# Sums over destinations by four spans of four tiles, 40 lanes each, in place of two spans of eight tiles, 76 lanes each

### What does this kernel compute?

```python
# layer 0
msgs = x[src] * (deg_inv_sqrt[src] * deg_inv_sqrt[dst])[:, None]
x = _layernorm(x + segment_sum(msgs, dst, n))
# layer 1: each edge has its own weights, made from its features
h = relu(edge_feat @ W1 + b1)
w = (h @ W2 + b2).reshape(e, 4, 8, 8)
s, v = x[:, :8][src], x[:, 8:].reshape(n, 8, 3)[src]
m0 = ALPHA * (einsum('ei,eio->eo', s * sh0, w_000) + C110 * einsum('eim,em,eio->eo', v, sh1, w_110))
m1 = ALPHA * (einsum('ei,em,eio->eom', s, sh1, w_011) + einsum('eim,eio->eom', v * sh0, w_101))
out = segment_sum(concat(m0, m1), dst, n) + self_interaction(x)
x = _layernorm(x + out)
```

### What does the change do?

The spans of a chunk become four of four tiles, the lanes of each 40. The halves in which a chunk's indices are loaded in the first layer, which had the same count as the spans, get a constant of their own; the constant HALVES inside the slower branch is renamed. Two small scratch tiles move, because they had lain in tiles whose sizes or uses change, and ScalarE waits for its own copy of before when it takes a unit's rows.

```diff
-SPC = 2
+SPC = 4
 TPS = TPC // SPC
-SW = 76
+HALVES = 2
+HALF = TPC // HALVES
+SW = 40
...
-        high = oh_all[0][:].rearrange("p t w -> p (t w)")[:, 0:DT]
+        high = sb("high", [P, DT])[:]
...
-        unit_rise = z_sq[:].rearrange("p g f -> p (g f)")[:, 3 * P - 32:3 * P - 32 + U]
+        unit_rise = z_row[:].rearrange("p g f -> p (g f)")[:, 2 * P + 64:2 * P + 64 + U]
...
-                    for v in range(SPC):
-                        a = chunk_tile(n) + v * TPS
+                    for v in range(HALVES):
+                        a = chunk_tile(n) + v * HALF
...
-                loads = SPC if layer == 0 else 1
+                loads = HALVES if layer == 0 else 1
...
                 if u >= 1:
                     act.wait_ge(s_placed, u)
+                    act.wait_ge(s_dsb, u)
                 act.activation(rows_u[:], ps_dense, ACT.Copy).then_inc(s_dsb, 1)
```

More of the change, by code:

```diff
@@ L405, in load_indices @@
                 if layer == 0:
-                    for v in range(SPC):
-                        a = chunk_tile(n) + v * TPS
-                        sp.dma_start(idx[k][:, v * TPS:(v + 1) * TPS],
-                                     src_d[a // TPC][:, a % TPC:a % TPC + TPS]).then_inc(s_idx[0][k], 16)
+                    for v in range(HALVES):
+                        a = chunk_tile(n) + v * HALF
+                        sp.dma_start(idx[k][:, v * HALF:(v + 1) * HALF],
+                                     src_d[a // TPC][:, a % TPC:a % TPC + HALF]).then_inc(s_idx[0][k], 16)
                 else:
@@ L710, in wide_sums @@
             def wide_sums(layer, rows, n, landed):
-                HALVES = TPC // 2
+                STEPS = TPC // 2
                 with pe.Fori(0, WIDES) as v:
@@ L717, in wide_sums @@
                         pe.wait_ge(s_msg, 2 * n + 2)
-                    for m in range(HALVES):
-                        pe.wait_ge(s_woh[layer], n * (WIDES * HALVES) + v * HALVES + m + 1)
+                    for m in range(STEPS):
+                        pe.wait_ge(s_woh[layer], n * (WIDES * STEPS) + v * STEPS + m + 1)
                         for t in range(2):
                             mm = pe.matmul(ps_wide[layer], rows[:, 2 * m + t, :], wide_oh[layer][:, t, :],
-                                           start=(m == 0 and t == 0), stop=(m == HALVES - 1 and t == 1))
+                                           start=(m == 0 and t == 0), stop=(m == STEPS - 1 and t == 1))
                         mm.then_inc(s_wmm[layer], 1)
-                pe.wait_ge(s_wmm[layer], (n + 1) * (WIDES * HALVES) + 1)
+                pe.wait_ge(s_wmm[layer], (n + 1) * (WIDES * STEPS) + 1)
                 pe.sem_inc(s_sum[layer], 1)
@@ L1127, in add_wide_sums @@
                     dve.wait_ge(s_wadd[layer], chain + 2 * v + 1)
-                    for m in range(HALVES):
-                        made = n * (WIDES * HALVES) + v * HALVES + m
+                    for m in range(STEPS):
+                        made = n * (WIDES * STEPS) + v * STEPS + m
                         dve.wait_ge(s_wmm[layer], made + 1)
```

### Where does the old version spend its time?

The page is one execution under the profiler, slowest core; times in us unless marked ns, Lnnn a source line. Parts: engine busy times, 40 slices in busy tenths (PEclk is TensorE's granted clock), DMA queues, the critical chain, the costliest instruction groups (busy, mean ns, idle before and its releaser), DMA issues.

```text
span 5242.1 us, 54873 instructions
## 1 busy us (share of the span) xinstructions
PE 3087.7 (59%) x20446; PEld 2016.5 (38%) x20446; DVE 2846.9 (54%) x4437; ACT 1302.7 (25%) x1563; POOL 2396.4 (46%) x2473
## 2 busy tenths in 40 slices
PE   5466666666666665555655555555556556655555
PEld 3344444444454443333333333333334333333333
DVE  8344444444454443555565555555656555655566
ACT  2344444444444451111111111111111111111111
POOL 2544444444344425555355534544445553555343
PEclk9787778877777787777777777777777777777777
DMA  2000000000000010000000000000000100000001
GB/s 47 9 8 9 8 8 7 9 8 9 7 8 9 9 23 14 21 18 18 16 19 21 19 16 18 18 18 18 20 18 19 21 18 16 19 21 19 14 20 26
DMA packets 187970, 84.78 MB, mean 16 GB/s; under 512 B 131337, under 2 KB 174153, under 8 KB 187721
## 3 DMA queue, kind: packets, MB, share of 16 engines
q0 software_dynamic: 78336, 40.26, 4.7%
q1 hardware_dynamic: 109385, 41.08, 3.5%
HBM read 76.34 MB, written 4.81 MB: 15 GB/s over the span
## 4 chain that ended last, share of the span: by engine, by line
DVE 28%; PE 28%; issue 25%; another core or an unknown queue 14%; ACT 4%; DVEq 1%; DMA 1%; SPq 0%; ACTq 0%
DVE stage L1388 9%; PE ps L862 7%; PE ps L749 6%; PE ps L706 6%; DVE prod_all L1378 4%; PE ps L764 4%; ACT room L555 3%; PE ps L855 3%; DVE prod_all L1207 2%; DVE prod_all L1372 2%; DVE oh L1095 2%; DVE room L1214 1%; DVE lane L1205 1%; PE ps L737 1%
## 5 line engine op out<-in xcount | busy, mean ns | idle before, releaser
L514 POOL DMA_INDIRECT xg<-x_table,idx x1664 | 1569.8, 943 | 1709.1 <-DVE stage L1362 985.2
L514 POOL DMA_INDIRECT xg<-scaled_x_table,idx x784 | 819.1, 1045 | 1060.8 <-issue 621.8
L862 PE MATMUL ps<-w2t,hT 128*128 128x256 f32 x3328 | 991.2, 439 | 329.2 <-issue 165.4
L1372 DVE TENSOR_TENSOR prod_all<-ps,stage 128x768 f32<-128x768 f32 x416 | 397.7, 956 | 1321.8 <-remote 718.9
L555 ACT ACTIVATE room<-ps 128x1089 bf16<-128x1089 f32 x720 | 827.6, 1199 | 1002.0 <-remote 594.8
L862 PEld LDWEIGHTS ps<-w2t,hT 128*128 128x128 f32 x3328 | 680.3, 215 | 857.0 <-issue 592.3
L749 PE MATMUL ps<-prod_all,lane 128*128 128x363 bf16 x2640 | 640.7, 357 | 598.6 <-DVE prod_all L1207 337.6
L706 PE MATMUL ps<-oh,stage 128*64 128x76 f32 x3328 | 349.8, 254 | 842.7 <-issue 642.5
L609 ACT ACTIVATE hT<-ps,b 64x512 f32<-64x512 f32 x416 | 284.0, 683 | 1995.5 <-remote 928.3
L1388 DVE TENSOR_REDUCE stage<-prod_all 128x192 f32<-128x1536 f32 x416 | 723.6, 1741 | 0.3 <-issue 0.3
L855 PE MATMUL ps<-efT,w 128*64 128x512 f32 x832 | 528.0, 713 | 175.2 <-issue 172.0
(11 more groups left out here) (144 smaller groups left out, 1393.1 us busy)
## 6 DMA issues: line engine op xcount, KB each, us to landing
efT<-in_efT SPq DMA_DIRECT2D x104, 256.0 KB
xg<-x_table,idx POOLq DMA_INDIRECT x1664
xg<-scaled_x_table,idx POOLq DMA_INDIRECT x784
sh<-in_sh SPq DMA_DIRECT2D x104, 32.0 KB
idx<-in_src SPq DMA_DIRECT2D x104, 8.0 KB
idx<-in_src SPq DMA_DIRECT2D x98, 4.0 KB
scaled_x_table<-room SPq DMA_DIRECT2D x2, 784.0 KB, 7.6
x_table<-x_sb SPq DMA_DIRECT2D x7, 224.0 KB, 4.4
```

The source lines that it names most:

```text
L514: pool.indirect_dma_start(rows[k][:, t, :], None, table, bass.IndirectOffsetOnAxis(ap=idx[k][:, t:t + 1], axis=0),).then_inc(s_g[layer][k] ...
L862: mm = pe.matmul(ps_w[j % 2][:, t, :], hT[j % 2][:, t * P:(t + 1) * P], w2t[:].rearrange("p c o i -> p (c o i)"), start=True, stop=True)
L1372: dve.tensor_tensor(prod[b][:, :, 0:3], ps_w[b][:, :, 0:3 * MUL * MUL].rearrange("p t (c o i) -> p t c o i", c=3, o=MUL), feat[k][:, cut]. ...
```

### How fast was the old version?

| what | value |
|---|---|
| median of 3 runs | 5263.36 us (5222.93 to 5267.98) |
| the profiled execution | 5244.01 us, span 5242.1 us |
| its granted TensorE clock, mean | 0.765 of full speed |
| busy, share of the span: PE / PEld / DVE / ACT / POOL | 59% / 38% / 54% / 25% / 46% |
| the chain that ended last: DVE / PE / issue / another core or an unknown queue | 28% / 28% / 25% / 14% |
| the instruction queues, q8 and q14 | 171 packets, 2.80 MB, and 78 packets, 0.64 MB |

### What happened to the run time?

Slower: a run takes 3.1% more time than it did.

The changed kernel took 5413.68 us, the median of 10 runs (5399.2 to 5424.07), against 5253.65 us before, also of 10 runs. The ratio is 1.0314, 95% interval 1.029 to 1.0338: 3.1% slower. The forecast was 5216 us with a range up to 5290 us.

A forecast was written before the change was run, and what follows sets the result against it. No engine's busy time was taken to bound the kernel, but chunk handovers with instructions or gathers arriving late. One-hots 50 + matmuls 30 - adds 33 = about 47 us off 5263.36 us: 5216 us, range 5145 to 5290.

The forecast's parts named there:

- The change touches neither: Both layers: late instructions or gathers, waits for issue (second 34.7%, first 10.6%) and unknown queue (7.6%, 23.8%), stay untouched.
- One-hot and adds, 0.67 us saved and 0.4 us added for a chunk: On VectorE: narrower one-hots take some 50 us off the path; four adds for two put 33 us on it.
- The matmuls, 30 us credited: On TensorE, a chunk's 32 passes: 0.6 us less, 92 us in all, a third credited because shorter matmuls wait longer.
- The way to the other side: Second layer: extra adds' instructions lengthen issue waits (about 1050 us) by 5%, savings vanish: about 5320 us; over 1% slower 0.14.

### Why was the prediction wrong?

**The main cause.** The two more adds stand ahead of the one-hot on VectorE. In the first layer they moved it 0.55 us later, and the narrower lanes made it shorter, so that it hardly ever holds up the issue of a gather any more. Before, it held up the third or fourth gather of nearly every chunk; 62 of that layer's 784 gather issues took over 1.2 us before and 13 after, and all of them together 819 us before and 761 us after. Without this break TensorE's results come late in half of the layer's 80 units: before it took a unit's rows, ScalarE sat idle 169.1 us in all, in place of 9.9 us. The first layer became 110 us longer (1834.0 to 1944.4 us).

Two runs tie the loss to this. With a GpSimd operation of about 0.6 us put between the second and the third gather of each chunk of the first layer, and all the work of VectorE and TensorE in place, ScalarE's idle time fell to 10.5 us, and the kernel went from 3.1% to 0.6% slower than before. With two of the four adds left out (and with them the sums of two spans), which brings the one-hot back onto a gather's issue, it was 0.6% faster. The second layer's 63 us are another matter, below.

In the first layer the one-hot reads both its operands, the relative destinations and the lanes, from SBUF; in the second the lanes lie in PSUM. Before the change, 49 of the first layer's gather issues began during a one-hot, and 48 of them took over 1.2 us; of the second layer's, 53 began during a one-hot, and none took over 0.95 us. The Trainium skill, "SBUF — State Buffer", section "SBUF: two separate sides", says that VectorE and GpSimd share one pair of SBUF ports, and that a VectorE instruction with two SBUF inputs holds it for its whole length against a GpSimd instruction that reads SBUF. By that rule the issue waits out the one-hot and then takes its usual time, and the trace agrees: a one-hot from 915.60 to 917.01 us, and an issue that ends at 917.89 us, 0.88 us later, where an undisturbed one takes 0.94 us.

**"The change touches neither" (the waits for issue and for an unknown queue).** This step failed. The forecast named the gathers as one of the things that bound the kernel, and then priced VectorE and TensorE as if they could not move them. The chain's share of issue stayed near 25%, but the unknown queue rose from 14% to 17%, and in the first layer, where the forecast had read 23.8%, to 31.8%.

**One-hot and adds, 0.67 us saved and 0.4 us added for a chunk.** The durations were near: the one-hot took 812 ns (745 ns forecast), the adds 1.12 us (1.0 us). What failed was crediting each by its share of the chain. In the first layer the two nearly cancel (1.91 us before, 1.85 us after), and their position decided. In the second layer they nearly cancel too: over its 104 chunks the one-hots took 62 us less (146.9 to 84.5 us) and the adds 59 us more (1.14 us in place of 0.57 us for a chunk), and on that layer's part of the chain the one-hots have 31 us less (70 to 39 us) and the adds 35 us more (33 to 68 us). Yet VectorE's idle time ahead of the products grew by 66 us (1321.8 to 1388.3 us), and the layer by 63 us. With two adds left out it took 3195.7 us, as before the change (3191.5 us): the 63 us hang on the two more adds, and the narrower one-hots and matmuls alone are worth nothing in it. Their own time does not explain them: with four adds and the matmuls alone widened to 76 columns again, that layer took 3222.4 us, and with four spans of 76 lanes 3221.9 us, each only about 30 us more than before.

**The matmuls, 30 us credited.** A pass took 42 ns (1.33 us for 32), less than the 50 to 55 ns forecast. With them widened to 76 columns again the changed kernel took 5417.01 us, nearly the same as with 40 (5413.68 us), so nothing of the credit shows. The forecast also took these matmuls' shares of the chain for nearly all of their time without waits; in the second layer 4.9% is 149 us, of 350 us busy. The lower granted clock is no cause of the whole loss either: it was 0.743 in the kernel with widened matmuls, 3.3% slower than before, and 0.744 in the one with the longer break, 0.6% slower.

**The way to the other side, 5320 us by more waits for issue.** Its side was right, its reason not. It put the loss into the second layer, by waits for issue that grow with the number of VectorE's instructions. On that layer's part of the chain issue did not grow (1126 us before, 1109 us after). The larger part of the loss was in the first layer, and most of it came back without one VectorE instruction less.

**What stays open.** Why TensorE's results come late while gathers run was not tried. In the kernel before, the first layer's units followed one another every 22.5 us on average; those in which 1 to 8 gathers were issued took 15.2 us, those with 9 to 15 26.5 us, and one after the last gather 11.8 us. The lost break is not the whole account of the first layer. The longer pause also helped the kernel before, by 0.8%, without a fall in ScalarE's wait, and with the pause in both kernels, on one chip, the changed one was still 1.3% slower: 64 us in the first layer, 29 us in the second. With the one-hot put ahead of the adds, ScalarE's wait fell to 79.2 us though hardly a gather was held up. How the two more adds lengthen the second layer is not shown.

### What carries over to other kernels?

Before pricing a change of one engine's steps, look at what they run into: a step that holds up another engine's queue can be doing useful throttling, and a shorter or later step takes that away. A step's share of the chain is not what a shorter step gives back: here the one-hots' part of the second layer's chain fell by 31 us, and with two adds left out the layer was no shorter than before. When a factor costs 72 us in one setting and 201 us in another, look for something that its position changes, not for its own price.

### What did the runs show of the hardware?

- A gather of 128 rows of 128 bytes took GpSimd 0.94 us to issue, and one came every 1.25 us; one that met a VectorE comparison with both operands in SBUF took 2.28 us, the remaining 1.40 us of the comparison and its own 0.88 us. The layer's longest, 4.13 us, met another VectorE operation with both operands in SBUF (3.41 us), and ended 0.82 us after it.
- The changed kernel's first layer ran faster when its gathers paused: 0.31 us added in each of 49 chunks, 15 us in all, and it took 1902.3 us in place of 1944.4 us.
- TensorE's f32 passes with 32 stationary columns took 72 ns each with 76 moving columns and 42 ns with 40, both at the full granted clock.
